# Attention sums of one head pair in one PSUM bank: three products into the same 65 columns, two pairs alternating, residual copy on ScalarE

## What was changed

All products of a pair go to one bank, in 4 blocks of 65 columns: the high probabilities by the high keys and the one, the high probabilities by the low keys (64 columns, added onto the first 64), the low probabilities by the high keys and the one. That makes twelve products per tile instead of eight, each with a weight load of its own. Pairs alternate between the two banks (`sums(p % 2)`), and TensorE waits at a pair's tile 0 for `ctx_norm` of the pair two before. `PV_STEPS` goes, and every step from 6 on has one tile. `copy_o_low`, the addition and their tiles and semaphores go; `normalise` moves from step 7 to step 6, waits for TensorE's last tile itself and multiplies straight from PSUM. The copy of the residual moves from VectorE to ScalarE (`save_x`, at step 2 of pair 2), and the second half of `post_a` becomes `post_v` a step later.

```diff
-PV_STEPS = {t: (t - LAG,) for t in range(LAG + 2, KT)}
-PV_STEPS[LAG + 1] = (0, 1)
-OW = 2 * DC + 1
+OW = DC + 1
...
+        def sums(r):
+            return ps_o[:, r, 0:2 * ST * OW].rearrange("p (h s c) -> p h s c", h=2, s=ST)
...
-            sp.wait_ge(post, (B - 1) * POST_OPS + 4)
+            sp.wait_ge(x_saved, B)
...
-            def copy_o_low(g):
-
-                act.wait_ge(pv_done, g * KT + KT)
-                if not (isinstance(g, int) and g == 0):
-                    act.wait_ge(ctx_sum, g)
-                copy(o_low[:, :, :, :], ps_oh[:, :, :, LOW:OW]).then_inc(low_read, 1)
...
+                            if p == 2 and t == 2:
+                                save_x(n - 1)
...
+            def save_x(m):
+                act.wait_ge(post, m * POST_OPS + 1)
+                copy(xs[:, bass.ds(m * XB, XB)], u[:, :, :].rearrange("p s m -> p (s m)")).then_inc(x_saved, 1)
...
             def p_kv(n, par, p, t):
 
                 g = n * NP + p
+                d = sums(p % 2)
+                if t == 0 and not (first(n) and p < 2):
+                    pe.wait_ge(ctx_norm, g - 1)
                 pe.wait_ge(p_done, g * KT + (t + 1))
-                for lo in range(2):
...
-                    for q in range(4):
-                        lhs = (probs_lo(t) if lo else probs_hi(t))[:, q * 128:(q + 1) * 128]
-                        w = DC + 1 if lo else OW
-                        o = (q % 2) * OW
-
-                        mm = pe.matmul(ps_o[:, q // 2, o:o + w], lhs, k3[par][:, t, 0:w],
-                                       start=(t == 0 and not lo and q % 2 == 0), stop=(t == KT - 1 and lo == 1),
-                                       skip_group_check=True)
+                for q in range(4):
+                    pe.matmul(d[:, q // 2, q % 2, :], probs_hi(t)[:, q * 128:(q + 1) * 128], k3[par][:, t, 0:OW],
+                              start=(t == 0 and q == 0), stop=False, skip_group_check=True)
+                for q in range(4):
+                    pe.matmul(d[:, q // 2, q % 2, 0:DC], probs_hi(t)[:, q * 128:(q + 1) * 128], k3[par][:, t, LOW:LOW + DC],
+                              start=False, stop=False, skip_group_check=True)
+                if t in LO_D:
+                    pe.wait_ge(lo_d, g * len(LO_D) + (LO_D.index(t) + 1))
+                else:
+                    pe.wait_ge(lo_p, g * len(LO_P) + (LO_P.index(t) + 1))
+                for q in range(4):
+                    mm = pe.matmul(d[:, q // 2, q % 2, :], probs_lo(t)[:, q * 128:(q + 1) * 128], k3[par][:, t, 0:OW],
+                                   start=False, stop=(t == KT - 1), skip_group_check=True)
                 mm.then_inc(pv_done, 1)
...
-                        for behind in PV_STEPS.get(t, ()):
-                            if behind == 0 and started:
-                                pe.wait_ge(inv_done, g)
-                                pe.wait_ge(ctx_sum, g)
-                            p_kv(n, par, p, behind)
+                        else:
+                            p_kv(n, par, p, t - LAG)
...
-            def normalise(g):
-
-                dve.wait_ge(low_read, g + 1)
-                dve.reciprocal(inv[:, :, :], ps_oh[:, :, :, ONE]).then_inc(inv_done, 1)
-                dve.tensor_tensor(ctx_r[:, :, :, :].rearrange("p s h d -> p h s d"), ps_oh[:, :, :, 0:DC], o_low[:, :, :, :],
-                                  ALU.add).then_inc(ctx_sum, 1)
+            def normalise(p, g):
+
+                d = sums(p % 2)
+                dve.wait_ge(pv_done, g * KT + KT)
+                dve.reciprocal(inv[:, :, :], d[:, :, :, ONE]).then_inc(inv_done, 1)
                 if not (isinstance(g, int) and g == 0):
                     dve.wait_ge(ct_done, g)
                 dve.wait_ge(inv_done, g + 1)
-                dve.wait_ge(ctx_sum, g + 1)
-                dve.tensor_tensor(ctx_m[:, :, :, :].rearrange("p s h d -> p h s d"), ctx_r[:, :, :, :].rearrange("p s h d -> p h s d"),
+                dve.tensor_tensor(ctx_m[:, :, :, :].rearrange("p s h d -> p h s d"), d[:, :, :, 0:DC],
                                   inv[:, :, :].unsqueeze(3).to_broadcast([128, 2, ST, DC]), ALU.mult).then_inc(ctx_norm, 1)
...
-                dve.wait_ge(post, o + 3)
-                dve.tensor_scalar(xs[:, c], u[:, :, :].rearrange("p s m -> p (s m)"), 1.0, None, ALU.mult).then_inc(post, 1)
+
+            def post_v(m):
+
+                o = m * POST_OPS
...
-                        if t == LAG + 1 and started:
-                            normalise(g - 1)
+                        if t == LAG and started:
+                            normalise((p - 1) % NP, g - 1)
+                        if p == 2 and t == 2 and not first(n):
+                            dve.wait_ge(post, (n - 1) * POST_OPS + 3)
...
+                            if p == 2 and t == 2:
+                                post_v(n - 1)
```

More of the change, by code:

```diff
@@ L47 @@
 QQ_DMAS = 16 * 6
-POST_OPS = 12
+POST_OPS = 11
 ROOT_OPS = 12
@@ L89, in build_xattn_ffn @@
         plo_last = sb("plo_last", [128, QW], F16)
-        o_low = sb("o_low", [128, 2, ST, DC])
         inv = sb("inv", [128, 2, ST])
-        ctx_r = sb("ctx_r", [128, ST, 2, DC])
         ctx_m = sb("ctx_m", [128, ST, 2, DC])
@@ L148, in build_xattn_ffn @@
         ps_x = ctx.enter_context(nc.psum_tensor("ps_x", [128, 512], F32))
-        ps_oh = ps_o[:, :, 0:ST * OW].rearrange("p h (s c) -> p h s c", s=ST)
         ps_xh = ps_x[:, :].bitcast(F16)
@@ L165, in build_xattn_ffn @@
         st_done, p_done, lo_d, lo_p, pv_done = (sem(s) for s in ("st_done", "p_done", "lo_d", "lo_p", "pv_done"))
-        low_read, ctx_sum, inv_done, ctx_norm = (sem(s) for s in ("low_read", "ctx_sum", "inv_done", "ctx_norm"))
+        inv_done, ctx_norm = sem("inv_done"), sem("ctx_norm")
         ct_done, ct_copied, ct_low = sem("ct_done"), sem("ct_copied"), sem("ct_low")
         dw_high, dw_low = sem("dw_high"), sem("dw_low")
-        proj_done, post, root = sem("proj_done"), sem("post"), sem("root")
+        proj_done, post, root, x_saved = (sem(s) for s in ("proj_done", "post", "root", "x_saved"))
         ut_done, ut_copied, gate_done, gate_out = (sem(s) for s in ("ut_done", "ut_copied", "gate_done", "gate_out"))
@@ L326, in _ @@
             pool.wait_ge(post, B * POST_OPS - 1)
+            pool.wait_ge(x_saved, B)
             for i in range(B * ST):
@@ L439, in batch @@
                         G = n * TB + (p * KT + t)
-                        if t == LAG and started:
-                            copy_o_low(g - 1)
                         act.wait_ge(st_done, G + 1)
@@ L471, in copy_ut @@
                 copy(ut[:, :, :], psum.rearrange("p (t q) -> p t q", t=2)).then_inc(ut_copied, 1)
+            def save_x(m):
+                act.wait_ge(post, m * POST_OPS + 1)
+                copy(xs[:, bass.ds(m * XB, XB)], u[:, :, :].rearrange("p s m -> p (s m)")).then_inc(x_saved, 1)
             def gate(m):
-                act.wait_ge(post, m * POST_OPS + 12)
+                act.wait_ge(post, m * POST_OPS + 11)
                 act.activation(gates[:, bass.ds(m * XB, XB)], z[:, :, :].rearrange("p s m -> p (s m)"),
@@ L479, in _ @@
             batches(act, batch)
-            copy_o_low(B * NP - 1)
             ctx_high(1, NP - 1, B * NP - 1)
+            save_x(B - 1)
             for k in range(2 + K_STEPS):
@@ L663, in transpose_u @@
             def transpose_u(m, psum=ps_x):
-                pe.wait_ge(post, m * POST_OPS + 10)
+                pe.wait_ge(post, m * POST_OPS + 9)
                 for mt in range(2):
@@ L737, in batch @@
                             elif p == 5 and not first(n):
-                                take_x((post, m * POST_OPS + 12))
+                                take_x((post, m * POST_OPS + 11))
                                 gate_mm(m)
@@ L943, in post_a @@
                     dve.bn_stats(stats[:, st, :], u[:, st, :]).then_inc(post, 1)
-                dve.wait_ge(post, o + 3)
-                dve.tensor_scalar(xs[:, c], u[:, :, :].rearrange("p s m -> p (s m)"), 1.0, None, ALU.mult).then_inc(post, 1)
+            def post_v(m):
+                o = m * POST_OPS
                 for st in range(ST):
                     dve.bn_aggr(mv[:, st, :], stats[:, st, :]).then_inc(post, 1)
-                dve.wait_ge(post, o + 6)
+                dve.wait_ge(post, o + 5)
                 dve.tensor_scalar(ve[:, :], mv[:, :, 1], 1e-5, None, ALU.add).then_inc(post, 1)
@@ L958, in post_root @@
                 if k == 0:
-                    dve.wait_ge(post, m * POST_OPS + 7)
+                    dve.wait_ge(post, m * POST_OPS + 6)
                     dve.tensor_scalar(rs[:, :].bitcast(I32), ve[:, :].bitcast(I32), 1, None, ALU.arith_shift_right).then_inc(root, 1)
@@ L978, in post_b @@
                 o = m * POST_OPS
-                dve.wait_ge(post, o + 8)
+                dve.wait_ge(post, o + 7)
+                dve.wait_ge(x_saved, m + 1)
                 for st in range(ST):
@@ L1040, in _ @@
             g = B * NP - 1
```

(4 more changed lines are left out.)

4 lines of the change are left out of this document (removed).

## The computation

```
q_hk   = (hidden_q @ Wq.T).reshape(b, s, H, K)             # H 16, K 128; b 8, s 256
q_big  = einsum('bshk,hkq->bshq', q_hk, w_kc_q)
kv_rope = kv_c * cos + rotate_half(kv_c) * sin               # l 1601, d 64
q_r    = einsum('bshq,hqr->bhsr', q_big, W_qr)
k_r    = einsum('bld,hdr->bhlr', kv_rope, W_kr)
scores = einsum('bhsr,bhlr->bhsl', q_r, k_r)
attn   = softmax(scores, axis=-1)
ctx_c  = einsum('bhsl,bld->bhsd', attn, kv_rope)             # the weighted sums
ctx_lat = einsum('bhsd,hkd->bshk', ctx_c, w_kc_kv)
x = x + ctx_lat.reshape(b, s, H * K) @ Wo.T                  # the residual
x = x + ffn(layernorm(x))                                     # gated, four steps
```

## Where the time went without the edit

| | us |
|---|---|
| median of 3 runs | 1297.57 (1295.97 to 1298.04) |
| the profiled execution | 1296.51, of which the span of the trace 1294.7 |
| TensorE matmuls busy | 1128.9 (87%), mean granted clock 0.94 |
| VectorE busy | 965.5 (75%) |
| GpSimd busy | 879.1 (68%) |
| ScalarE busy | 679.0 (52%) |

### Its profile

How to read it: one execution, slowest core, us unless ns; L and a number is a source line. 1 busy time by engine, 2 the same in 40 slices (tenths; PEclk the granted TensorE clock), 3 DMA queues, 4 the chain that set the end, 5 groups by cost and what they waited for, 6 DMA issues and landing times.

```text
span 1294.7 us, 33181 instructions
## 1 busy us (share of the span) xinstructions
PE 1128.9 (87%) x11524; PEld 732.1 (57%) x11524; DVE 965.5 (75%) x1747; ACT 679.0 (52%) x1219; POOL 879.1 (68%) x796
## 2 busy tenths in 40 slices
PE   5889999979997998989997998889997999899452
PEld 4546565656664665656664665656664666556340
DVE  3378788787868777787868777777878778787548
ACT  1546566445654565445654665446653566466232
POOL 1148977676776776676766876776776777577283
PEclk9889999989998999989998999989998999999755
DMA  9020001000100001000100000000100012000001
GB/s 328 19 66 14 14 14 30 11 14 10 28 11 14 13 14 28 9 14 10 31 9 12 14 14 26 11 14 14 27 12 10 14 25 68 9 16 3 2 2 65
DMA packets 41262, 34.25 MB, mean 26 GB/s; under 512 B 7608, under 2 KB 38648, under 8 KB 40640
## 3 DMA queue, kind: packets, MB, share of 16 engines
q1 hardware_dynamic: 40512, 27.79, 7.6%
q10 hardware_dynamic: 576, 4.19, 0.9%
HBM read 17.27 MB, written 2.10 MB: 15 GB/s over the span
## 4 chain that ended last, share of the span: by engine, by line
PE 72%; DVE 17%; issue 8%; ACT 1%; DMA 1%; DVEq 0%; SPq 0%; ACTq 0%
PE ps_o L632 20%; PE ps_s L705 11%; PE ps_s L704 11%; PE ps_m L578 11%; DVE mx L900 6%; PE ps_x L566 3%; PE ps_x L649 3%; DVE big L931 2%; PE ps_x L589 2%; DVE sq L967 1%; PE ps_x L513 1%; PE ps_x L641 1%; PE ps_x L512 1%; DMA plo_all<-wqr_dram 1%; PE ps_x L676 1%
## 5 line engine op out<-in xcount | busy, mean ns | idle before, releaser
L204 POOL TENSOR_TENSOR plo_all<-big 128x512 f16<-128x512 f32 x640 | 695.4, 1107 | 329.6 <-ACT big L446 328.4
L900 DVE TENSOR_REDUCE mx<-ps_m 128x1 f32<-128x512 f32 (+1 forms) x832 | 547.9, 666 | 233.7 <-PE ps_m L578 209.0
L446 ACT ACTIVATE big<-ps_s 128x512 f32<-128x512 f32 x768 | 458.3, 597 | 415.0 <-PE ps_s L705 407.6
L632 PE MATMUL ps_o<-k,big 128*128 128x129 f16 x3072 | 303.0, 223 | 38.9 <-DVE inv L918 33.7
L578 PE MATMUL ps_m<-k_hi,qq 128*128 128x512 f16 x768 | 297.5, 388 | 36.6 <-DVE mx L900 34.1
L704 PE MATMUL ps_s<-qq,k_hi 128*128 128x512 f16 (+1 forms) x832 | 319.9, 384 | 5.2 <-issue 5.2
L705 PE MATMUL ps_s<-qq,k_lo 96*128 96x512 f16 (+1 forms) x832 | 321.5, 386 | 0.0
L632 PEld LDWEIGHTS ps_o<-k,big 128*128 128x128 bf16 x3072 | 222.5, 99 | 159.8 <-DVE inv L918 56.6
L632 PE MATMUL ps_o<-k,plo_all 128*128 128x65 f16 x3072 | 221.9, 195 | 0.0
L632 PEld LDWEIGHTS ps_o<-k,plo_all 128*128 128x128 f16 x3072 | 169.2, 99 | 0.0
L578 PEld LDWEIGHTS ps_m<-k_hi,qq 128*128 128x128 f16 x768 | 76.7, 100 | 142.5 <-DVE mx L900 51.3
(11 more groups left out here) (194 smaller groups left out, 1005.4 us busy)
## 6 DMA issues: line engine op xcount, KB each, us to landing
qq<-q_hi SPq DMA_DIRECT2D x256, 32.0 KB, 1.9
qq<-q_lo SPq DMA_DIRECT2D x128, 32.0 KB, 1.9
tables<-kv_dram SPq DMA_DIRECT2D x8, 384.0 KB
big<-wq_dram ACTq DMA_DIRECT2D x1, 2048.0 KB, 16.5
xs<-x_dram SPq DMA_DIRECT2D x4, 512.0 KB, 18.9
big<-wo_t_dram SPq DMA_DIRECT2D x1, 2048.0 KB, 12.7
tables<-d_w_dram SPq DMA_DIRECT2D x2, 1024.0 KB, 6.3
out_dram<-big SPq DMA_DIRECT2D x8, 256.0 KB, 2.2
```

The source lines that it names most:

```text
L204: eng.tensor_tensor(probs_lo(t)[0:r, :], probs(t)[0:r, :], probs_hi(t)[0:r, :], ALU.subtract).then_inc(done, 1)
L446: act.activation(probs(t)[0:r, :], ps_s[0:r, (p * KT + t) % 2, :], ACT.Exp, scale=1.0 / SC).then_inc(p_done, 1)
L632: mm = pe.matmul(ps_o[:, q // 2, o:o + w], lhs, k3[par][:, t, 0:w], start=(t == 0 and not lo and q % 2 == 0), stop=(t == KT - 1 and lo == ...
L900: dve.tensor_reduce(o, i, AX.X, ALU.max).then_inc(mx_read, 1)
```

## Expected

TensorE was taken to set the pace, standing still once per head pair for VectorE's reciprocal. Gains of 34 + 21 + 1.5 less 5 gave 51.5 off 1296.5, so 1245, or 1246 as median; range 1230 to 1268.

## Measured

Faster: a run takes 3.3% less time than it did.

The changed kernel takes 1253.9 us (median; 1251.3 to 1256.4) against 1297.8 for the one before: a ratio of 0.967, interval 0.965 to 0.969, or 43.9 us less. Forecast were 1246 and the range 1230 to 1268. The profiled execution took 1251.3, span 1249.5, 45.2 less than that of before.

What follows compares the result with a forecast made beforehand.

Steps and rivals of the forecast that it cites:

- The stall of ordinary pairs: Steps 6 and 7: TensorE's 0.73 us wait per pair for VectorE's reciprocal goes with alternating banks; 34 us gained.
- What I named as late next: Ordinary pairs: VectorE's earlier normalising has its wait covered; GpSimd's low half of tile 0 keeps 1.5 us margin.
- Pair 2: Batches 1 to 7: most of 3.9 us lost to late VectorE and the 1.2 GHz clock returns; 21 us gained.
- What came back: Pair 2: 0.7 of the 3.9 us stays lost, the row of maxima at step 11 coming about 0.5 us late.
- a VectorE relieved of the copy: Pair 2: moving the 0.43 us residual copy to ScalarE was counted as helping VectorE finish its readings earlier.
- The short products: Weighted sums: eight narrow products replace four wide ones, 6 ns more per tile over 832 tiles; 5 us lost.
- the upper bound of 16: Short products at 31 ns each, with a slow one in every group, would lose 16 us.
- The rival on which the sign hung: Strided weight loads cannot follow 30 ns apart, so the kernel is slower, up to 1426 us; chance 0.12.
- The rule of the Trainium skill: A 128-column weight load takes some 107 ns, so twelve would take 1.28 us per tile.
- Pair 3, nothing: Its stalls of 2.32 and 2.85 us from VectorE's root operations stay; nothing counted, 10 us either way.
- The end, 1.5 us: Last pair's chain loses the low-sums copy, hand-over and addition, and the residual's DMA leaves earlier; 1.5 us gained.
- 34.7 ns: Pace per short product at which the 56 us of removed stalls would be used up.

Runs made afterwards that it cites:

- Experiment 1: The changed kernel with all pairs in one bank, tile 0 waiting for the normalising of the pair just before: 1297.1 us.
- experiment 8: The kernel of experiment 4 with VectorE's low half of the transposed context (ctx_low) at step 9 instead of 10: 1211.4 us.
- experiment 2: The changed kernel with the residual's copy back on VectorE, in pair 2 behind the statistics: 1249.3 us.
- experiment 9: The kernel of experiment 8 with the residual's copy back on VectorE: 1209.3 us.
- before: The kernel before the change, unedited: 1297.8 us.
- experiment 4: The changed kernel with GpSimd's key preparation one place earlier, behind pairs 0, 1 and 3 instead of 1, 2 and 3: 1221.6 us.
- experiment 7: The kernel before the change with GpSimd's key preparation behind pairs 0, 1 and 3, as in experiment 4: 1260.9 us.
- after: The changed kernel as described, without further edits: 1253.9 us.
- experiment 5: The changed kernel with the 65- and 64-column products of each block of query rows one behind the other: 1258.0 us.

## Looking back

### Why the prediction was right, point by point

- **The stall of ordinary pairs, 34 us.** 33.1 measured in steps 6 and 7, or 34.9 when their own 0.016 per step is put back. Experiment 1 shows that the changed kernel needs the second bank for it. How much the shorter normalising alone would give, with tile 0 left in step 7, stays open. What I named as late next did not come: until the last step TensorE's weighted sums wait neither for GpSimd's low halves nor for VectorE.
- **Pair 2, 21 us.** 20.5 measured, 19.8 of it in the seven batches that I counted, and the stretch at 1.2 GHz is gone as forecast. What came back is 0.4 us of wait at step 8, where I had put it at step 11: TensorE's transpose waits for VectorE's product, here in batch 2.

```profile
379.54 0.41 PE L640 MATMUL ps_x<-ident,ctx_m 128*128 128x128 f32 x2 [0.23 <-DVE ctx_m L919]
```

VectorE is late there because its low half of tile 2 takes 1.47 us behind GpSimd's (375.77 against 375.65), as in experiment 8. So a VectorE relieved of the copy, which I had in the working, is no part of the gain (experiments 2 and 9); with the copy moved and one bank, most of it goes (experiment 1).
- **The short products, 5 us.** The term that was mis-sized. I took 6 ns per tile; it is 16, or 13 us over 832 steps, near the upper bound of 16. My rows had this number: in *before* the narrow products already went 30.3 ns apart on average (one of the four 33.9, the others 29.2) and the wide ones 56.6, and 8 x 30.3 - 4 x 56.6 is 16. I had set the products too near the fastest, 29.2. This is most of the distance between 1246 and 1253.9.
- **Strided weight loads.** The rival on which the sign hung did not come. The loads of the high half last 99 ns as before and now stand behind 30 ns products. The rule of the Trainium skill, "TensorE: Matmul & The Clock Gate", section "LDWEIGHTS (loading the stationary operand)", that I set against the trace would have made the kernel slower; the runs side with the trace, with twelve loads and products in 0.36 us.
- **Pair 3, nothing.** 1.1 us lost in all, between -1.0 and +1.5 in each batch. That the roots' collision with GpSimd's key preparation causes most of the stall is now shown by taking that away (experiments 4 and 7), not only argued.
- **The end, 1.5 us.** 1.2.

Terms as measured: 33.1 + 20.5 - 11.4 - 1.1 + 1.2 = 42.3, and 2.9 of the prologue's own variation make up the 45.2 of the profiled pair of executions.

### What to carry to other kernels

When a reader and the next writer share one accumulator, a second bank takes the wait away. A faster reader helps only as long as the writer isn't moved up by as much: with one bank and tile 0 a step earlier the kernel was no faster than before. Try the faster reader with the writer left in its place too, which was not done here. To free the bank the products were made narrower and more numerous, so work out the pace per product at which the removed wait is used up (34.7 ns here) and compare it with the mean pace of the nearest rows, not with their best. And look at the next stall before polishing this one: moving four GpSimd operations up in a table gave 32 us in *after* and 36 in *before*, some three quarters of what the whole change gave or more.

### What the chip showed beyond expectation

- Most narrow products with a full weight load each keep 29 ns, also with weights read at every second 16-bit element, but the order costs: 33 ns behind each 64-column product when they alternate with 65-column ones (experiment 5), 34 behind the first of a group of four (*after*), and 34 behind the second of a group that doesn't change at all (*before*). The cause is open.
- A VectorE operation on two elements per partition lasts 0.15 to 2.83 us, by what GpSimd does at that moment. When two 512-column operations that read SBUF twice meet, the second to start took 0.4 us (GpSimd) or 0.8 us (VectorE) longer, and so moving 0.43 us of work onto VectorE can shorten the pair (experiment 9).
